# Experts' down products as one fp32 pass, half of the weighing on GpSimd, and a reordered router chain

### What is the reference?

```python
h2 = rmsnorm(X, norm2_w).reshape(B * S, d)
logits = h2 @ router_w
probs = jax.nn.softmax(logits, axis=-1)
topw, topi = jax.lax.top_k(probs, TOP_K)          # 2 of 8 experts
topw = jax.nn.softmax(topw, axis=-1)
combine = jnp.sum(jax.nn.one_hot(topi, N_EXPERTS, dtype=h2.dtype) * topw[..., None], axis=1)
shared = swiglu(h2, sh_gate, sh_up, sh_down)
gate = jnp.einsum('td,edf->etf', h2, e_gate)
up = jnp.einsum('td,edf->etf', h2, e_up)
eout = jnp.einsum('etf,efd->etd', jax.nn.silu(gate) * up, e_down)
spec = jnp.einsum('etd,te->td', eout, combine)
moe_out = (shared + spec).reshape(B, S, d)
return X + moe_out
```

### What does the change do?

- Gate and up weights are still split; the down weights are loaded whole into `w_down` by one DMA. The rounding on ScalarE (`hidden_high`) and the subtraction on GpSimd (`hidden_low`) go, and down is one fp32 matmul on `hid`.
- `weigh` of half 0's routed units is done by GpSimd, half 1's stays on VectorE.
- The combine weights come from tanh in place of exp; steps of the router chain are joined.
- The slots of the router chain are others, `LAG` is 6 for 10, and `hid` has 32 buffers for 16.

```diff
-    LAG = 10
-    NA = 8
+    LAG = 6
...
+        w_down = fb("w_down", [P, NE, FF])
...
-        NH = 16
+        NH = 32
...
-        TAIL = (("context_rows", 1, 3), ("output_projection", 6, 4), ("residual", 6, 4), ("rms", 7, 6),
-                ("rms_root", 7, 6), ("rms_scale", 9, 7), ("h2_rows", 13, 8), ("h2_rest", 14, 10),
-                ("logits", 15, 10), ("best_logit", 15, 11), ("logits_exp", 15, 11), ("find_first", 17, 11),
-                ("find_second", 20, 11), ("difference", 22, 12), ("difference_exp", 23, 12),
-                ("block_residual", 24, 24), ("shares", 24, 13), ("combine", 25, 14),
-                ("combine_rows", 29, 17), ("combine_out", 30, 17))
+        TAIL = (("context_rows", 1, 4), ("output_projection", 3, 5), ("residual", 4, 6), ("rms", 5, 6),
+                ("rms_root", 5, 8), ("rms_scale", 7, 8), ("h2_rows", 9, 10), ("h2_rest", 10, 12),
+                ("logits", 11, 11), ("best_logit", 12, 11), ("logits_tanh", 12, 11), ("find_second", 14, 11),
+                ("difference", 16, 12), ("difference_tanh", 17, 13), ("block_residual", 20, 26),
+                ("combine", 19, 13), ("combine_rows", 21, 17), ("combine_out", 22, 18))
...
-                while hidden < min(u - 1, max(weighed - (u < 2 * NM), NF)):
-                    steps.append(("hidden", hidden, 0))
-                    hidden += 1
...
                 sp.wait_ge(s_wlo, WPARTS * (e - 1))
-                sp.dma_start(w_raw[:, e % 2, :], w_experts[:, e, :]).then_inc(s_we[e % 2], 16)
+                sp.dma_start(w_raw[:, e % 2, :], w_experts[:, e, 0:2 * FF]).then_inc(s_we[e % 2], 16)
+                if e == 2:
+                    sp.dma_start(w_down[:, :, :], w_experts[:, :, 2 * FF:3 * FF]).then_inc(s_wd, 16)
...
-                piece = slice(i * 3 * FF // WPARTS, (i + 1) * 3 * FF // WPARTS)
+                piece = slice(i * 2 * FF // WPARTS, (i + 1) * 2 * FF // WPARTS)
                 pool.tensor_tensor(w_lo[:, e, piece], w_raw[:, e % 2, piece], w_hi[:, e, piece], ALU.subtract).then_inc(s_wlo, 1)
 
-            def hidden_low(u):
-
-                pool.wait_ge(s_ahi, u + 1)
-                pool.tensor_tensor(act_lo[:, u % NA, :], hid[:, u % NH, :], act_hi[:, u % NA, :], ALU.subtract).then_inc(s_alo, 1)
+            def weigh(u):
+                h, e = u // NM, u % NM // NF - 1
+                if u % NF == 0 and e % (E // 4) == 0:
+                    pool.wait_ge(s_cld[h][e // (E // 4)], 16 * (E // 4))
+                pool.wait_ge(s_prod, u + 1)
+                pool.tensor_tensor(hid[:, u % NH, :], hid[:, u % NH, :], cb[h][:, e].rearrange("p t n -> p (t n)"), ALU.mult).then_inc(s_wtd[h], 1)
...
-                elif kind == "logits_exp":
+                elif kind == "logits_tanh":
                     act.wait_ge(s_lgm, a + 1)
-                    act.activation(rt[:, 1], rt[:, 0], ACT.Exp).then_inc(s_lge, 1)
+                    act.activation(th[:, 0], lg_less[:, :], ACT.Tanh, scale=0.5).then_inc(s_lge, 1)
...
-                elif kind == "weigh":
+                elif kind == "weigh" and a >= NM:
                     weigh(a)
...
-                pe.wait_ge(s_alo, u + 1)
-                exactly(dst[:, 0:HT], weights(u, 2), act_hi[:, u % NA, :], act_lo[:, u % NA, :], u % NM == 0, u % NM == NM - 1).then_inc(s_dn, 1)
+                if u % NM < NF:
+                    pe.wait_ge(s_prod, u + 1)
+                else:
+                    pe.wait_ge(s_wtd[u // NM], u % NM - NF + 1)
+                at = u % NF * P
+                pe.matmul(dst[:, 0:HT], w_down[:, u % NM // NF, at:at + P], hid[:, u % NH, :], start=(u % NM == 0), stop=(u % NM == NM - 1), skip_group_check=True).then_inc(s_dn, 1)
```

More of the change, by code:

```diff
@@ L93, in adaln_block @@
         minus_half = sb("minus_half", [P, NT])
-        e_base = sb("e_base", [P, NT])
         st6 = sb("st6", [P, NT, 6])
@@ L264, in adaln_block @@
         ks = fb("ks", [P, NP, T], BF16)
-        w_hi = fb("w_hi", [P, NE, 3 * FF], F32R)
-        w_lo = fb("w_lo", [P, NE, 3 * FF], F32R)
-        w_raw = fb("w_raw", [P, 2, 3 * FF])
+        w_hi = fb("w_hi", [P, NE, 2 * FF], F32R)
+        w_lo = fb("w_lo", [P, NE, 2 * FF], F32R)
+        w_raw = fb("w_raw", [P, 2, 2 * FF])
+        w_down = fb("w_down", [P, NE, FF])
         t512 = fb("t512", [P, NT, D])
@@ L297, in adaln_block @@
         r1 = fb("r1", [P, 8, TPH])
+        lg_less = fb("lg_less", [P, TPH * (E + 1)])
+        less, second = lg_less[:, 0:TPH * E].rearrange("p (t e) -> p t e", e=E), lg_less[:, TPH * E:]
+        th = fb("th", [P, 3, TPH * (E + 1)])
         comb = fb("comb", [P, TPH, E])
@@ L301, in adaln_block @@
         h2_lo = fb("h2_lo", [P, T], F32R)
-        act_hi = fb("act_hi", [P, NA, HT], F32R)
-        act_lo = fb("act_lo", [P, NA, HT], F32R)
         dT = fb("dT", [P, T])
@@ L358, in adaln_block @@
         s_prod = sem("silu_times_up")
-        s_wtd = sem("expert_hidden_weighted")
-        s_ahi = sem("expert_hidden_high")
-        s_alo = sem("expert_hidden_low")
+        s_wtd = [sem(f"expert_hidden_weighted{h}") for h in range(2)]
+        s_wd = sem("down_weights_loaded")
         s_y0 = sem("residuals_added")
@@ L432, in expert_steps @@
             steps += [("gate_up", 0, 0), ("values", last, 1), ("weighted", len(groups) - 1, 0), ("silu", 0, 0), ("gate_up", 1, 0), ("silu", 1, 0)]
-            weighed = hidden = 0
+            weighed = 0
             for u in range(2 * NM + LAG):
@@ L507, in _ @@
             for e in range(2):
-                sp.dma_start(w_raw[:, e, :], w_experts[:, e, :]).then_inc(s_we[e], 16)
+                sp.dma_start(w_raw[:, e, :], w_experts[:, e, 0:2 * FF]).then_inc(s_we[e], 16)
             def store(i, first, n, part, broadcast, ready, value):
@@ L574, in _ @@
             pool.memset(minus_half[:, :], -0.5).then_inc(s_const, 1)
-            pool.memset(e_base[:, :], 2.718281828459045).then_inc(s_const, 1)
             for e in range(E):
                 pool.memset(rank[:, :, e:e + 1], float(E - e)).then_inc(s_const, 1)
-            pool.wait_ge(s_const, 4 + E)
+            pool.wait_ge(s_const, 3 + E)
             def root(s_from, value, src, small, dst, s_to):
@@ L709, in _ @@
                     root(s_rms2, (a + 1) * TPH, sums[:, mine], 1, rstd_f[:, mine], s_rms2s)
-                elif kind == "difference_exp" and a == 1:
-                    pool.wait_ge(s_dd, 2)
-                    pool.tensor_tensor(r1[:, 5, :], e_base[:, 0:TPH], r1[:, 4, :], ALU.pow).then_inc(s_de, 1)
                 elif kind == "block_residual":
@@ L718, in _ @@
                     pool.tensor_tensor(x_tok[:, mine, :], x_tok[:, mine, :], t512[:, mine, :], ALU.add).then_inc(s_y0, 1)
-                elif kind == "hidden":
-                    hidden_low(a)
+                elif kind == "weigh" and a < NM:
+                    weigh(a)
         @block.scalar
@@ L881, in silu @@
                 act.activation(sl[:, u % NGU, :], bank(3 + u % NGU)[:, 0:HT], ACT.Silu).then_inc(s_sl, 1)
[L883 to L892, removed]
             for kind, a, b in order:
@@ L912, in _ @@
                     h2_rows_out(a)
-                elif kind == "logits_exp":
+                elif kind == "logits_tanh":
                     act.wait_ge(s_lgm, a + 1)
-                    act.activation(rt[:, 1], rt[:, 0], ACT.Exp).then_inc(s_lge, 1)
-                elif kind == "difference_exp" and a == 0:
-                    act.wait_ge(s_dd, 1)
-                    act.activation(r1[:, 5, :], r1[:, 4, :], ACT.Exp).then_inc(s_de, 1)
+                    act.activation(th[:, 0], lg_less[:, :], ACT.Tanh, scale=0.5).then_inc(s_lge, 1)
+                elif kind == "difference_tanh":
+                    act.wait_ge(s_dd, a + 1)
+                    act.activation(r1[:, 5, :], r1[:, 4, :], ACT.Tanh, scale=0.5).then_inc(s_de, 1)
                 elif kind == "silu":
                     silu(a)
-                elif kind == "hidden":
-                    hidden_high(a)
                 elif kind == "down_out":
@@ L1171, in wide, with first_of @@
                 return r1[:, i, :].unsqueeze(2).broadcast_to([P, TPH, E])
+            def first_of(pick):
+                link(dve.tensor_reduce(r1[:, 1, :], pick, AX, ALU.max))
+                link(dve.tensor_tensor(pick, pick, wide(1), ALU.is_equal))
             def best_logit(h):
@@ L1177, in best_logit @@
                 link(dve.tensor_reduce(r1[:, 1, :], lg, AX, ALU.max))
-                link(dve.tensor_tensor(rt[:, 0], lg, wide(1), ALU.subtract))
+                link(dve.tensor_tensor(less, lg, wide(1), ALU.subtract))
                 dve.sem_inc(s_rel_dve, 1)
+                link(dve.scalar_tensor_tensor(rt[:, 2], less, 0.0, rank[:, :, :], ALU.is_ge, ALU.mult))
+                first_of(rt[:, 2])
+                link(dve.scalar_tensor_tensor(rt[:, 3], rt[:, 2], -3e38, less, ALU.mult, ALU.add))
@@ L1180, in best_logit @@
+                link(dve.tensor_reduce(second, rt[:, 3], AX, ALU.max))
                 dve.sem_inc(s_lgm, 1)
```

(38 more changed lines are left out.)

### What did one profiled run look like?

The page is one execution under the profiler, slowest core; times in us unless marked ns, Lnnn a source line. Parts: engine busy times, 40 slices in busy tenths (PEclk is TensorE's granted clock), DMA queues, the critical chain, the costliest instruction groups (busy, mean ns, idle before and its releaser), DMA issues.

```text
span 243.0 us, 3747 instructions; the slowest of 8 cores (237.2 to 243.0 us)
## 1 busy us (share of the span) xinstructions
PE 195.3 (80%) x1263; PEld 127.0 (52%) x1263; DVE 170.7 (70%) x373; ACT 108.6 (45%) x214; POOL 139.4 (57%) x224
## 2 busy tenths in 40 slices
PE   6697067999999786968727978898978939699994
PEld 6455013434589675924202333343434939599992
DVE  3274899999699863053955778778895576976990
ACT  2125400000120045153513878778689556555760
POOL 2132399595699992030043667678577354465992
PEclk9679655999999997597975999999999997979998
DMA  6200000000000000211680222012220500006001
GB/s 141 57 0 0 1 0 3 0 1 0 0 0 3 0 0 0 56 77 43 167 177 3 67 65 65 19 51 66 67 66 3 151 24 0 0 7 171 3 0 43
DMA packets 10162, 9.71 MB, mean 40 GB/s; under 512 B 1312, under 2 KB 8544, under 8 KB 10144
## 3 DMA queue, kind: packets, MB, share of 16 engines
q1 hardware_dynamic: 9856, 9.09, 14.0%
q10 hardware_dynamic: 288, 0.39, 0.6%
HBM read 8.02 MB, written 1.46 MB: 39 GB/s over the span
## 4 chain that ended last, share of the span: by engine, by line
DVE 36%; PE 33%; DMA 10%; POOL 8%; issue 5%; ACT 5%; SPq 1%; DVEq 0%; POOLq 0%; ACTq 0%
DVE negm L1135 8%; POOL act_lo L698 6%; DVE sh L1057 4%; DVE sprod L1055 4%; PE psum L1353 3%; DMA ks<-score_rows 3%; PE psum L1494 3%; DMA wmod_sb<-wmod 3%; PE psum L1313 3%; PE psum L1534 2%; DVE tb L1038 2%; DVE lm L1029 2%; DMA cb_first<-combine_rows 2%; PE psum L1563 2%; DVE tmp L1028 2%
## 5 line engine op out<-in xcount | busy, mean ns | idle before, releaser
L1135 DVE TENSOR_REDUCE negm<-psum 128x1 f32<-128x512 f32 x64 | 40.8, 685 | 14.7 <-PE psum L1494 13.2
L698 POOL TENSOR_TENSOR act_lo<-hid,act_hi 128x256 fp32r<-128x256 f32 x36 | 28.6, 818 | 16.4 <-ACT act_hi L892 16.3
L843 ACT ACTIVATE ex<-psum 128x1024 f32<-128x1024 f32 x32 | 31.8, 1020 | 8.1 <-PE psum L1519 7.8
L1494 PE MATMUL psum<-ks,qs 64*128 64x512 bf16 x64 | 22.7, 404 | 4.8 <-DMA ks<-score_rows 4.4
L1534 PE MATMUL psum<-ex,v_ext 128*32 128x256 f32 x256 | 21.3, 406 | 2.6 <-ACT ex L843 2.5
L1563 PE MATMUL psum<-h_hi,w_hi 128*128 128x256 f32 x72 | 21.7, 302 | 0.5 <-DVE hid L1237 0.4
L1237 DVE TENSOR_TENSOR hid<-psum,ex 128x256 f32<-128x256 f32 x36 | 15.0, 418 | 8.7 <-ACT ex L881 8.5
L1564 PE MATMUL psum<-h_hi,w_lo 128*128 128x256 f32 x72 | 21.0, 291 | 0.0
L1565 PE MATMUL psum<-h_lo,w_hi 128*128 128x256 f32 x72 | 21.0, 291 | 0.0
L892 ACT ACTIVATE act_hi<-hid 128x256 fp32r<-128x256 f32 x36 | 15.0, 416 | 13.1 <-DVE hid L1244 12.0
L1346 PE MATMUL psum<-amp,ident 128*128 128x512 f32 x16 | 11.7, 883 | 9.5 <-POOL amp L624 9.5
(11 more groups left out here) (258 smaller groups left out, 459.7 us busy)
## 6 DMA issues: line engine op xcount, KB each, us to landing
w_raw<-w_experts SPq DMA_DIRECT2D x9, 384.0 KB, 3.3
cb_first<-combine_rows SPq DMA_DIRECT2D x8, 128.0 KB, 3.3
ex<-combine_rows SPq DMA_DIRECT2D x8, 128.0 KB, 3.3
score_rows<-parts SPq DMA_DIRECT2D x2, 288.0 KB, 2.9
qs<-score_rows SPq DMA_DIRECT2D x2, 288.0 KB, 5.7
ks<-score_rows SPq DMA_DIRECT2D x2, 288.0 KB, 7.2
wmod_sb<-wmod ACTq DMA_DIRECT2D x1, 384.0 KB, 6.7
score_rows<-parts SPq DMA_DIRECT2D x2, 192.0 KB, 2.4
```

The lines of the kernel that those rows point to most:

```text
L698: pool.tensor_tensor(act_lo[:, u % NA, :], hid[:, u % NH, :], act_hi[:, u % NA, :], ALU.subtract).then_inc(s_alo, 1)
L843: act.activation(ex[:, n % NX], psum[:, 3 + 2 * (n % 2):5 + 2 * (n % 2), :], ACT.Exp, scale=SCALE).then_inc(s_ex, 1)
L1135: dve.tensor_reduce(negm[:, w % 2, i // 2, i % 2:i % 2 + 1], ring_bank(u), AX, ALU.max, negate=True).then_inc(s_rel_dve, 1)
L1494: pe.matmul(dst, qs[head(g), p, tt * P:(tt + 1) * P], ks[head(g), p, :], start=True, stop=True, tile_position=(64 * g, 0)).then_inc(s_ring, 1)
```

### How long did it take before?

| | before |
|---|---|
| time, median of 3 runs | 245.37 us (244.4 to 246.79) |
| profiled execution | 244.72 us |
| its span, slowest core | 243.0 us (cores 237.2 to 243.0) |
| PE / PEld busy | 195.3 us (80%) / 127.0 us (52%) |
| VectorE (DVE) busy | 170.7 us (70%) |
| GpSimd (POOL) busy | 139.4 us (57%) |
| ScalarE (ACT) busy | 108.6 us (45%) |
| from 190 us to the end (53 us): PE / DVE / POOL / ACT busy | 42.7 / 37.5 / 31.7 / 29.3 us |
| granted TensorE clock, 190-200, 200-210, 210-220, 220-230, 230-243 us | 0.98, 0.85, 0.83, 1.00, 0.91 |

### What was predicted before the run?

TensorE was to bind the experts stage: 187 us start, 42 for units, 3 other TensorE work, 1 clock dips and leftover waits, 4 more, giving a 237 us span; forecast 239.4 us, range 234 to 244.5.

### Faster or slower?

Change in run time: +1.3%.

The changed kernel is slightly slower: 246.65 us (median of 12 runs, 244.59 to 248.19) against 245.14 us for the kernel before on the same chip, and a ratio of 1.013 with a 95% interval of 1.007 to 1.019. The profiled execution took 246.46 us.

The account below looks back on a forecast made before the run.

Parts of the forecast that it names:

- GpSimd's subtraction closes the kernel: Experts stage before the change: thirteen low halves in a row on GpSimd, 11.27 us, hold up the last down product.
- TensorE would bind: Experts stage: TensorE sets the pace, as VectorE needs 1.12 us a unit and GpSimd's weighings have slack.
- a down product of 0.45 us: Experts stage: estimated time of one fp32 down on TensorE, against 0.36 us for the three-pass down.
- 42 us for 36 units: Experts stage: TensorE time for all units, each 0.72 us of gate and up plus a 0.45 us down.
- the 3.83 us in which TensorE waited for half 1's scaled rows: Experts stage: this TensorE hole should mostly close, since VectorE no longer waits for the combine weights before it.
- GpSimd's weighing: Early experts stage: sixteen weighings for half 0 move to GpSimd, some 14 us, where they have slack.
- the router chain moved into the score windows may start the stage 1 us later: Ahead of the experts stage: moving the chain earlier delays the stage's start from about 186 to 187 us.
- The strongest other side: Attention delayed 3 us, half the longer fp32 work at 1.2 GHz costing 8 us, about 249 us; slower given 0.09.

### Why was the prediction wrong?

The main cause of the slower time is the new place of half 0's router chain in the order of steps. With nothing but its old slots put back, the changed kernel took 238.14 us, 0.975 of the kernel before (0.967 to 0.983), where the whole change took 246.65 us (1.013). With nothing but the new slots, the kernel before took 252.8 us (1.034). The forecast was 239.4 us for the whole change, close to what the change is worth without the move. Half 1's new slots, the smaller `LAG` and the larger number of `hid` buffers were never put back alone.

**What was right: the experts' stage.** The prediction said that GpSimd's subtraction closes the kernel, that TensorE would bind once it is gone, with a down product of 0.45 us and 42 us for 36 units, and that the 3.83 us in which TensorE waited for half 1's scaled rows would mostly go. Measured: a down of 0.43 us, 1.14 us a unit or 41 us for 36, no such wait, and a stage of 45.5 to 46.0 us where it was 50.9 to 56.0 us. GpSimd's weighing took 11.7 us where some 14 were allowed, and nothing waited for it. Some of this gain has a source that the prediction didn't name: before, the clock stood at 0.50 for 3.4 to 10.2 us inside the stage, and now at 1.00 nearly throughout. At half speed that was worth some 2 to 5 us, an estimate that takes TensorE as what set the pace in these stretches.

**The step that failed: "the router chain moved into the score windows may start the stage 1 us later".** It started 2.2 to 12.8 us later, core by core, and 9.5 us later on the slowest (195.4 us against 185.9 us). The term counted the moved steps as a short delay; it left out that they stop VectorE, GpSimd and TensorE in the score windows, and that the clock follows. Two things were missed, of about equal size on the slowest cores.

First, room. Before, the steps from the second logit on ran in the 7 us or so between the last scores and the first gate product, where VectorE takes no maxima. Moved ahead of the last maxima they stand in the way of the engine that sets the pace there, and so do the early ones. This costs at the full clock too: in the kernel before with only the new slots, three cores kept 1.00 to their last score product, and from the first to the last they took 63.0 to 63.5 us, 3.7 to 5.1 us more than the same cores with the old slots. With only the steps from the second logit on back in their old slots, the changed kernel went from 1.013 to 1.0025 of before, so these cost about 1%.

Second, the clock, through what the early steps stop. The root of half 0 came to stand ahead of the split of the row maxima in GpSimd's queue; TensorE stood idle for 1.66 us waiting for the split, on every core. On three of them the granted clock went from 1.00 to 0.50 (2.4 to 1.2 GHz) within a microsecond of the stall's end and stayed there for 17 to 20 us of the score windows; on the other five it fell 6 to 10 us later, for some 7 us of them. From the first to the last score product the three took 68.1 to 68.4 us (58.1 to 59.9 us on all cores before), against 63.5 to 65.0 us on the others, and their spans of 244 us set the time. That the idle time sets off the early fall is shown: with three throw-away products in it, no core's clock fell before 170 us, where four had, and the changed kernel ran at 0.994 of before (0.990 to 0.999) in place of 1.013, some 4.6 us less for more work. The Trainium skill, page "TensorE: Matmul & The Clock Gate", section "What's actually happening", says that a clock gate is set by how busy TensorE has been recently; the filled stall agrees with that. The long stay at 0.50 is not explained by it: on core 2 TensorE was busy 24.7 of the 26 us from 168 to 194 us.

The early root does not do it alone: with only the projection, residual, squares and root early, the clock of six cores fell for 3.4 us and recovered before 170 us, and the kernel took 240.36 us (0.982). It takes the early scale, logit and first-logit steps as well, which bring it to 1.0025, some 5 us. Why the clock comes back at once in one arrangement and not in the other, while TensorE shows 4.3 to 5.0 busy us of 5 in each stretch from 170 us on, was not settled. Nor was why the clock fell right at the stall on three cores and later on the other five. What is left between 0.994 and 0.975 belongs to the rest of the move; no run parts the steps' own length from the falls of the clock behind their stalls.

**The strongest other side** was named as a delayed attention of 3 us and 8 us at 1.2 GHz, 249 us in all. Both parts came, but it put the slower clock into the experts' fp32 work. There the clock was 1.00 from 200 to 230 us on all eight cores; it fell in the score windows instead. That the sum of this case, 249 us, lies near the 246.65 us measured is in part luck. It was priced as a remote case; the clock was 1.00 from 155 to 190 us before, and that a reordered wait could change this was left out.

**What the move would have brought** is small: with the old slots the experts' stage is 46.0 to 47.3 us, about 1 us longer. Little waits for the combine weights, since the first routed down comes behind nine units of gate and up in any case: with the old slots GpSimd waited 5.4 us for them on core 2, and TensorE 1.0 us for half 1's scaled rows.

### What carries over to other kernels?

A step moved earlier isn't free because its result comes sooner: look for which engine sets the pace where it lands, and what stands behind it in the queue of every engine it touches, here the split of the maxima behind a root on GpSimd. In a stage where TensorE waits in short pieces, a further stall can cost more than its length through the clock: here filling one of 1.66 us gave back some 4.6 us. A few throw-away products in the wait test that, and are cheap. When parts of a change act in different stages, put each back alone: here some 6 us of gain (0.975) and 9 us of loss came out as 1.3%.

### What did the runs show of the hardware?

- The lower clock can long outlast the stall behind which it begins: on core 2 of the changed kernel it held from 167.5 to 194.8 us with TensorE busy 24.7 of the 26 us from 168 to 194, while in the kernel with the early root alone it was back after 3.4 us on all six cores that fell there.
- A VectorE product of two fp32 tiles in SBUF took less time where GpSimd was quiet. The weighing of half 1 took a mean of 0.697 us before, with GpSimd subtracting beside it, and 0.416 us in the changed kernel, with GpSimd idle from 224 to 240 us. The product `hid`, one of whose inputs lies in PSUM, took 0.418 us before and 0.423 us after. The Trainium skill, "GPSIMD Engine Reference", section "8. Key points", says that GpSimd shares its SBUF interfaces with VectorE and that instructions with two SBUF inputs contend; these rows agree.
- An fp32 product of 256 columns shows as two matmul records, 0.43 us together at 2.4 GHz, against 0.12 us for one fp32r pass of the same shape: 0.07 us more than the three passes that it replaces.
